# Head table and query weights reordered, and the last expert pass put on ungated rows

### Which function is being tuned?

```python
x = x + attn_a(layernorm(x))      # 16 heads of 64, one shared k/v head, 2 null keys, l2-normed q and k, causal
x = x + ffn(layernorm(x))
x = x + attn_b(layernorm(x))      # one head of 128, with biases, causal
x = x + ffn(layernorm(x))

def ffn(x):                       # 8 experts, top 2, hidden width 176
    scores = sigmoid(x @ gate_w.T)
    sel = top_k(scores + expert_bias, 2)
    h = square(relu(bf16((x * scores[sel]) @ w_up[sel].T)))      # bf16 inputs, the score on the input row
    routed = sum over the two of h @ w_down[sel].T               # bf16
    hs = square(relu(x @ shared_w_up.T))                         # f32
    return routed + hs @ shared_w_down.T
```

### What does the change do?

The head table loses its two 64-wide rows and keeps five columns; ScalarE's queue loads it first of all. The bound that those rows served now comes from the scaled column, turned into a row by one more transpose. The query weights come in three pieces (256, 256 and 512 columns), and `kvw` is issued after the first. GpSimd issues the load of `half` after its third power for the queries and not before the first.

The last expert pass is written anew as `last_experts`. The eight experts' up weights are copied by GpSimd, and their down weights by 24 SBUF-to-SBUF transfers of SyncE, into six groups that hold 32 hidden rows of four experts each, so that 6 groups of 512 columns cover 176 hidden rows of 8 experts (before: 4 units of 128 rows and 2 of 64, for two or four experts each, also 512 columns). The up products take the centred rows without gate (`z16`), relu and square follow, and then one multiplication by the squared gates, spread over the 32 rows of each expert (`g2`, four transposes in place of sixteen); the square of the reciprocal deviation is applied when the sum leaves PSUM, and x is divided by it beforehand (`xv`). GpSimd squares group 0, VectorE 1 to 4, ScalarE group 5 and the shared expert. The output is stored in two halves, by SyncE and ScalarE.

```diff
+ROWS = 32
+GROUPS = 6
...
-HEAD = [("qs", 1), ("ks", 1), ("gamma", 1), ("bq", 1), ("bk", 1), ("qs_row", DH), ("ks_row", DH)]
+HEAD = [("qs", 1), ("ks", 1), ("gamma", 1), ("bq", 1), ("bk", 1)]
...
-SPINS_START, SPINS_COPY, SPINS_QUERIES, SPINS_X, SPINS_HOP, SPINS_NORM, SPINS_EXP = 20, 10, 4, 3, 3, 3, 5
-SPINS_SIMS, SPINS_LATE = 14, 14
+SPINS_START, SPINS_COPY, SPINS_QUERIES, SPINS_X, SPINS_HOP, SPINS_NORM, SPINS_EXP = 17, 6, 4, 3, 3, 3, 5
+SPINS_SIMS, SPINS_LATE, SPINS_MEANS, SPINS_GATES, SPINS_DOWN = 14, 14, 4, 3, 4
...
-        s_ld_wq = [sem(f"load_wq{i}") for i in range(2)]
+        s_ld_wq = [sem(f"load_wq{i}") for i in range(3)]
...
+        sdn_rest = sb("sdn_rest", [P, DIM])
+        wup4, wdn4 = [sb(n, [P, GROUPS, 2, P], BF16) for n in ("wup4", "wdn4")]
...
+        up_banks = [two[:, 0], two[:, 1], ring[2], ring[3], two[:, 0], two[:, 1]]
+        row_banks = [ring[0], ring[3]]
...
             sp.dma_start(x[:], x_in.rearrange("(t p) d -> p t d", p=P)).then_inc(s_ld_x, 16)
-            sp.dma_start(wq[:, 0:512], wq_in[:, 0:512]).then_inc(s_ld_wq[0], 16)
-            sp.dma_start(head[:], head_in).then_inc(s_ld_head, 16)
+            sp.dma_start(wq[:, 0:256], wq_in[:, 0:256]).then_inc(s_ld_wq[0], 16)
             sp.dma_start(kvw[:], kvw_in).then_inc(s_ld_kvw, 16)
-            sp.dma_start(wq[:, 512:], wq_in[:, 512:]).then_inc(s_ld_wq[1], 16)
+            sp.dma_start(wq[:, 256:512], wq_in[:, 256:512]).then_inc(s_ld_wq[1], 16)
+            sp.dma_start(wq[:, 512:], wq_in[:, 512:]).then_inc(s_ld_wq[2], 16)
             sp.dma_start(wout[:], wout_in).then_inc(s_ld_wout, 16)
             sp.dma_start(late[:], late_in).then_inc(s_ld_late, 16)
...
             for t in range(TILES):
-                sp.wait_ge(s_x[t], 4)
-            sp.dma_start(out.rearrange("(t p) d -> p t d", p=P), x[:]).then_inc(s_stored, 16)
-            sp.wait_ge(s_stored, 16)
+                sp.dma_start(sdn_rest[t * DH:(t + 1) * DH, :], sdn_in[0:DH, 1, :]).then_inc(s_ld_sdn_rest, 16)
+            sp.wait_ge(s_ld_half, 16)
+            for a in range(4):
+                to = slice(a * ROWS, (a + 1) * ROWS)
+                for r in range(GROUPS):
+                    if r < 4:
+                        rows, chunks = slice(r * ROWS, (r + 1) * ROWS), slice(a, a + 5, 4)
+                    else:
+                        at = a % 2 * DH + (r - 4) * ROWS
+                        rows, chunks = slice(at, at + ROWS), slice(EXPERTS + a // 2, EXPERTS + a // 2 + 3, 2)
+                    sp.dma_start(wdn4[to, r], wdn[rows, chunks, :]).then_inc(s_l_down_weights, 16)
+            sp.wait_ge(s_x[LONG_FIRST[0]], 4)
+            sp.dma_start(out[P:SEQ, :], x[:, LONG_FIRST[0]]).then_inc(s_stored, 16)
+            sp.wait_ge(s_stored, TILES * 16)
...
-            pool.wait_ge(s_ld_wq[1], 16)
-            pool.dma_start(half[:], half_in).then_inc(s_ld_half, 16)
             query_norms(0)
             key_norms()
             query_norms(1)
             key_rstds()
             query_norms(2)
+            pool.wait_ge(s_ld_wq[2], 16)
+            pool.dma_start(half[:], half_in).then_inc(s_ld_half, 16)
...
+            def last_experts(order):
+                for i, t in enumerate(order):
+                    pool.wait_ge(s_tanh, TILES + i + 1)
+                    nc.gpsimd.tensor_scalar(score[:, t], th[:, t], -0.5, 0.5, ALU.mult, ALU.add).then_inc(s_score, 1)
+                pool.wait_ge(s_l_relu, 1)
+                nc.gpsimd.tensor_tensor(hs[:, 0], hl[:, 0], hl[:, 0], ALU.mult).then_inc(s_l_sq_pool, 1)
+
+            pool.wait_ge(s_ld_half, 16)
+            for weights, r0, n in ((wup, 0, 4), (wup_rest, 4, 2)):
+                for q in range(2):
+                    for_four = weights[:, 4 * q:4 * q + 4].rearrange("p a (r i) -> p r a i", i=ROWS)
+                    nc.gpsimd.tensor_copy(wup4[:, r0:r0 + n, q].rearrange("p r (a i) -> p r a i", i=ROWS), for_four).then_inc(s_l_up_weights, 1)
             norm_rstd(1)
...
-            experts(1)
+            last_experts(LONG_FIRST)
...
+            dve.wait_ge(s_ld_head, 16)
+            nc.vector.scalar_tensor_tensor(qk_scale[:], hd("qs"), SIM_SCALE, hd("ks"), op0=ALU.mult,
+                                           op1=ALU.mult).then_inc(s_qk_scale, 1)
             dve.wait_ge(s_xaT_psum, 2)
             dve.wait_ge(s_consts, 2)
             nc.vector.tensor_copy(xaT[:, NULLS:NULLS + SEQ], ring[3][:, 0:SEQ]).then_inc(s_xaT, 1)
-            dve.wait_ge(s_ld_head, 16)
-            nc.vector.scalar_tensor_tensor(qk_scale[:], hd("qs"), SIM_SCALE, hd("ks"), op0=ALU.mult,
-                                           op1=ALU.mult).then_inc(s_qk_scale, 1)
-            tt(bound[:], hd("qs_row"), hd("ks_row"), ALU.mult).then_inc(s_shift_chain, 1)
-
+            dve.wait_ge(s_qk_rows, 1)
+            nc.vector.tensor_reduce(bound_max[:, 0:1], tr[:, 0:DH], AX.X, ALU.max, apply_absolute_value=True).then_inc(s_shift_chain, 1)
             dve.wait_ge(s_shift_chain, 1)
-            nc.vector.tensor_reduce(bound_max[:, 0:1], bound[:], AX.X, ALU.max, apply_absolute_value=True).then_inc(s_shift_chain, 1)
+            ts(bound_max[:, 1:2], bound_max[:, 0:1], -1.0, EXP_ROOM, ALU.mult, ALU.add).then_inc(s_shift_chain, 1)
             dve.wait_ge(s_shift_chain, 2)
-            ts(bound_max[:, 1:2], bound_max[:, 0:1], -SIM_SCALE, EXP_ROOM, ALU.mult, ALU.add).then_inc(s_shift_chain, 1)
-            dve.wait_ge(s_shift_chain, 3)
             ts(shift[:], bound_max[:, 1:2], 0.0, None, ALU.min).then_inc(s_shift, 1)
...
-            experts(1, LONG_FIRST)
-            take_first(3)
+            def close(t):
+                dve.wait_ge(s_y_psum[t], 3)
+                dve.wait_ge(s_l_rstd2, 1)
+                ts(x[:, t], y_banks[3][t], rstd2r[:, t:t + 1], None, ALU.mult).then_inc(s_x[t], 1)
+
+            def last_experts(order):
+                stage = 3
+                norm_stats(stage, order)
+                dve.wait_ge(s_ve, stage)
+                nc.vector.reciprocal(rstd2r[:], ve[:]).then_inc(s_l_rstd2, 1)
+
+                done = TILES
+                dve.wait_ge(s_gate_sums, 1)
+                for i, t in enumerate(order):
+                    dve.wait_ge(s_l_logits, i + 1)
+                    nc.vector.scalar_tensor_tensor(centred[:, t], gate_sums[:], mv[:, t, 0:1], row_banks[t][:, P:P + EXPERTS],
+                                                   op0=ALU.mult, op1=ALU.subtract).then_inc(s_centred, 1)
+
+                dve.wait_ge(s_l_z_psum, 1)
+                nc.vector.tensor_copy(z16[:], ring[1][:, 0:SEQ]).then_inc(s_l_z16, 1)
+
+                dve.wait_ge(s_ebias, 1)
+                for i, t in enumerate(order):
+                    dve.wait_ge(s_tanh, done + i + 1)
+                    nc.vector.scalar_tensor_tensor(biased[:, t, 0:EXPERTS], th[:, t], -0.5, ebias_half[:, t], op0=ALU.mult,
+                                                   op1=ALU.add).then_inc(s_biased, 1)
+                dve.wait_ge(s_consts, 5)
+                for i, t in enumerate(order):
+                    dve.wait_ge(s_biased, done + i + 1)
+                    nc.vector.max(top[:, t, :], biased[:, t, :]).then_inc(s_top, 1)
+                for i, t in enumerate(order):
+                    dve.wait_ge(s_top, done + i + 1)
+                    nc.vector.match_replace(marked[:, t, :], top[:, t, :], biased[:, t, :], -LARGEST).then_inc(s_marked, 1)
+                dve.wait_ge(s_score, done + TILES)
+                for i, t in enumerate(order):
+                    dve.wait_ge(s_marked, done + i + 1)
+                    nc.vector.scalar_tensor_tensor(gate_w[:, t], marked[:, t, 0:EXPERTS], -LARGEST, score[:, t],
+                                                   op0=ALU.is_equal, op1=ALU.mult).then_inc(s_gate_w, 1)
+                first = order[0]
+                dve.wait_ge(s_gate_w, TILES + 1)
+                gate_rows = gate_w[:, first].unsqueeze(2).to_broadcast([P, EXPERTS, ROWS])
+                tt(gate_wide[:, first], gate_rows, gate_rows, ALU.mult).then_inc(s_l_wide_dve, 1)
+
+                def squared(r):
+                    tt(hs[:, r], hl[:, r], hl[:, r], ALU.mult).then_inc(s_l_sq_dve, 1)
+
+                def gated(first, count=1):
+                    rows = slice(first, first + count)
+                    tt(hg[:, rows], hs[:, rows], g2[:].unsqueeze(1).to_broadcast([P, count, 2 * SEQ]), ALU.mult).then_inc(s_l_gated, 1)
+
+                dve.wait_ge(s_l_up, 3)
+                ts(hl[:, 2], up_banks[2][:], 0.0, None, ALU.max).then_inc(s_l_relu_dve, 1)
+                dve.wait_ge(s_l_relu_dve, 1)
+                squared(2)
+                dve.wait_ge(s_l_relu, 2)
+                squared(1)
+                dve.wait_ge(s_l_g2, 1)
+                dve.wait_ge(s_l_sq_dve, 1)
+                gated(2)
+                dve.wait_ge(s_l_sq_pool, 1)
+                gated(0)
+                dve.wait_ge(s_l_sq_dve, 2)
+                gated(1)
+                dve.wait_ge(s_l_relu, 3)
+                squared(3)
```

(167 more changed lines are left out.)

### What does the profiler show before the change?

The page is one execution under the profiler, slowest core; times in us unless marked ns, Lnnn a source line. Parts: engine busy times, 40 slices in busy tenths (PEclk is TensorE's granted clock), DMA queues, the critical chain, the costliest instruction groups (busy, mean ns, idle before and its releaser), DMA issues.

```text
span 71.9 us, 1623 instructions; the slowest of 8 cores (70.1 to 71.9 us)
## 1 busy us (share of the span) xinstructions
PE 62.2 (87%) x611; PEld 50.5 (70%) x611; DVE 45.1 (63%) x151; ACT 31.2 (43%) x80; POOL 24.6 (34%) x56
## 2 busy tenths in 40 slices
PE   3996299949997979999999989999949999899950
PEld 2674299838685867897899867679737767597740
DVE  0062429699749599609553686997742658889920
ACT  5200232983782997950000334485213522529810
POOL 5300046899495712980000087100120004750000
PEclk9999999999999999999999999999999999999999
DMA  0948951996000000000000000000000000000002
GB/s 0 98 102 251 363 227 36 141 200 131 5 0 0 0 0 0 9 0 0 0 9 0 0 0 5 0 0 9 0 0 0 0 0 0 5 0 0 9 0 73
DMA packets 1704, 3.01 MB, mean 42 GB/s; under 512 B 160, under 2 KB 1056, under 8 KB 1696
## 3 DMA queue, kind: packets, MB, share of 16 engines
q1 hardware_dynamic: 1552, 2.05, 10.8%
q0 software_dynamic: 144, 0.85, 6.6%
HBM read 3.62 MB, written 0.13 MB: 52 GB/s over the span
## 4 chain that ended last, share of the span: by engine, by line
PE 68%; DMA 9%; ACT 7%; DVE 5%; issue 4%; POOL 2%; SPq 1%; DVEq 0%; ACTq 0%
PE ring L742 24%; PE two L742 19%; DMA head<-in_head 9%; PE yb L742 8%; PE ring L977 5%; PE tr L742 4%; PE tr L859 3%; ACT qsq L648 2%; PE ring L946 1%; ACT xT L702 1%; POOL rstd L269 1%; DVE centred L547 1%; DVE tT L553 1%; ACT p L669 1%; POOL p L294 1%
## 5 line engine op out<-in xcount | busy, mean ns | idle before, releaser
L742 PE MATMUL ring<-idle 128*128 128x256 bf16 x66 | 9.6, 303 | 1.1 <-DVE idle L373 1.1
L269 POOL TENSOR_TENSOR rstd<-ve,neghalf 128x2 f32<-128x2 f32 x3 | 2.1, 704 | 23.5 <-DVE ve L358 23.5
L742 PEld LDWEIGHTS ring<-idle 128*128 128x128 bf16 x66 | 7.1, 109 | 2.5 <-DVE idle L373 1.1
L742 PE MATMUL two<-vals,p 128*64 128x65 f32 x192 | 6.9, 225 | 0.2 <-POOL p L294 0.2
L283 POOL TENSOR_TENSOR rn<-ss,neghalf 128x8 f32<-128x8 f32 x4 | 6.6, 1646 | 0.8 <-DVE ss L445 0.6
L742 PEld LDWEIGHTS two<-vals,p 128*64 128x64 f32 x192 | 6.1, 137 | 0.9 <-issue 0.5
L669 ACT ACTIVATE p<-ring,shift 128x508 f32<-128x508 f32 x8 | 5.1, 684 | 3.7 <-PE ring L742 3.7
L742 PE MATMUL ring<-q,k_hi 128*128 128x508 f32 (+3 forms) x14 | 5.2, 381 | 1.0 <-issue 1.0
L294 POOL TENSOR_SCALAR_AFFINE_SELECT p<-p 128x128 f32<-128x128 f32 (+1 forms) x16 | 4.3, 294 | 5.0 <-ACT p L669 4.8
L713 ACT ACTIVATE hr<-two 128x512 bf16<-128x512 f32 x8 | 4.6, 596 | 3.0 <-PE two L742 2.8
L742 PE MATMUL ring<-q,k_lo 128*128 128x508 f32 (+3 forms) x14 | 4.9, 372 | 0.0
(11 more groups left out here) (192 smaller groups left out, 150.1 us busy)
## 6 DMA issues: line engine op xcount, KB each, us to landing
half<-in_half POOLq DMA_DIRECT2D x1, 832.0 KB, 8.1
wq<-in_wq SPq DMA_DIRECT2D x2, 256.0 KB, 6.1
wout<-in_wout SPq DMA_DIRECT2D x1, 512.0 KB, 7.5
late<-in_late SPq DMA_DIRECT2D x1, 396.0 KB, 8.0
kvw<-in_kvw SPq DMA_DIRECT2D x1, 129.5 KB, 6.5
x_sb<-in_x SPq DMA_DIRECT2D x1, 128.0 KB, 2.7
sdn<-in_sdn SPq DMA_DIRECT2D x1, 128.0 KB, 7.7
out<-x_sb SPq DMA_DIRECT2D x1, 128.0 KB, 1.9
```

The costliest lines, as they stand in the source:

```text
L269: nc.gpsimd.tensor_tensor(rstd[:], ve[:], neghalf[:, 0:TILES], ALU.pow).then_inc(s_rstd, 1)
L742: return nc.tensor.matmul(out_, lhsT, rhs, start=start, stop=stop, skip_group_check=True)
```

### What were the times without the change?

| what | value |
|---|---|
| time, median of 3 runs | 73.9 us (73.85 to 74.05) |
| the profiled execution | 73.7 us, its span on the slowest core 71.9 us |
| spans of the eight cores | 70.1 to 71.9 us |
| busy share of the span | PE 87%, PEld 70%, DVE 63%, ACT 43%, POOL 34% |
| busy PE, 0 to 8.6 us | 5.50 us |
| busy PE, 59 to 72 us | 9.94 us |
| granted TensorE clock | 1.00 in every stretch |
| DMA, issue to landing | x 2.7 us, head 6.3 us, kvw 6.5 us, out 1.9 us |
| packets | 1704, of these 160 under 512 bytes |

### Did it help?

Change in run time: -3.6%.

The changed kernel takes 71.49 us (median of 4 runs, 71.36 to 73.02), against 73.97 us for the kernel before in the same session. The ratio is 0.9644, with a 95% interval of 0.9579 to 0.9709: 2 to 3 us faster.

The account below looks back on a forecast made before the run. The prediction took the start (first projection waiting for the head table) and the last expert pass (ScalarE setting its length) to lie on the path that sets the end: 73.9 − 1.8 − 0.6 = 71.5 us, between 70.7 and 72.4 us.

Parts of the forecast that it names:

- fewer idle products: Start, on TensorE: named with the 0.47 us scaling as letting the first projection start near 6.1 us; no size of its own.
- The table leaves the path: Start: head table, small and first on its own queue, lands like x (2.7 us), before the transposes end near 5.5 us.
- The size of the start's gain: Start of the kernel: 1.8 us was put as the gain that reaches the queries' chain.
- near 6.1 us: Start: the first projection could begin then instead of at 8.57 us; first query-weight piece, taken at 6.3 us, bounds it next.
- Nothing given back in the middle: Behind the queries' chain, up to the last pass: nothing is altered, so no change in time was forecast.
- The last pass: Last expert pass: gates ready at 62.6 us as before, copies out of PSUM ending at 69.0 instead of 69.58 us, 0.6 us less.
- ScalarE's work behind the gates: Last pass: ScalarE sets the length with relus, copies and squares, 5.4 us behind the gates, so 68.0 us.
- What came behind it: Last pass, after ScalarE: one gated product (0.4), the last down products (0.3) and the copy (0.3), ending at 69.0 us.
- The halved store lands as the whole one did: End of the kernel: the output stored in halves lands about as the whole store did; no gain or loss was put on it.
- The sum: Whole kernel: 73.9 − 1.8 (start) − 0.6 (last pass) = 71.5 us.
- The way to a slower kernel: kvw and second query piece no earlier, start gives 0.5 us, ScalarE's and VectorE's chain costs 1 us more: 74.4 us; slower 0.04.
- the 7.8 us of the forecast: Start: landing of kvw, which the keys need, at some 7.8 us instead of 8.7 us, with about a third less ahead.

### Why was the prediction right in sum and wrong in two of its terms?

The main cause of the gain: at the start of the kernel the slowest core's TensorE no longer waits for the head table. Before, the scaling that feeds its first query product started at 8.04 us, when the table landed; now the first query product of the slowest core comes at 7.34 us instead of 8.57 us. With the start alone changed (table, pieces of the weights, fewer idle products) the kernel took 72.18 us against 73.81 us (ratio 0.9757, 0.9664 to 0.985), and that product came at 7.32 us. The second part is the last expert pass, 10.90 us before and 10.04 us after on every core; with it alone changed the kernel took 73.0 us (0.995, 0.9898 to 1.0003).

- **The table leaves the path: right.** Before, it landed 3.6 to 6.3 us after its issue, depending on the core, and the slowest core waited longest. On ScalarE's queue it lands in 1.9 to 2.4 us (2.3 to 3.1 us in the run with the start alone changed). What counts is how much lies ahead of it: at five columns but behind a 256 KB piece it took up to 5.4 us, the first product of the slowest core came at 8.49 us, and the ratio was 0.9789 (0.9678 to 0.99, which overlaps the changed kernel's 0.9579 to 0.9709); behind a 128 KB piece on the same SyncE queue it took at most 3.8 us and the kernel 71.33 us, as good as the changed one. So on SyncE's queue the smaller piece ahead is enough for a table of five columns. Whether ScalarE's queue would be enough beside the old 256 KB piece, and whether the old width would do harm now, was not tried. The Trainium skill, "DMA: Bandwidth & Descriptors", section "Queues, rings and completion order", has each DMA engine take turns between the queues it has work for; the 2.1 us beside SyncE's loads agree with that.
- **The table is not the whole of the start's gain: a term that the forecast did not part.** It spoke of "fewer idle products" and gave them no price. Before, only four of the eight cores waited for the scaled rows, the two slowest among them. On the next one, at 7.76 us, the rows were ready at 6.85 us and ten idle products ran until then. An estimate from these rows: with the early table alone the slowest core would have started at some 7.8 us, 0.8 us of the 1.23 us, and the other 0.4 us would come of the idle products, 17 and 6 instead of 20 and 10. No run has the early table with the old idle products. The reverse was run: with the fewer idle products but a late table the slowest core's first product came at 8.49 us, so they alone do not bring the gain.
- **The size of the start's gain: 1.8 us forecast, 1.23 us measured in the profiled executions.** The step that failed is the first product "near 6.1 us", held at most by its weights to 6.3 us. On the slowest core no weights were waited for: they landed by 5.6 us. There x was taken up at 3.87 us and not at 3.49 us, the four transposes took 1.08 us where core 0's took 0.63 us, and six idle products stood until 7.3 us though the scaled rows were ready at 6.47 us. The forecast took TensorE's times of before from one core whose rate had risen by then. Without the six idle products the slowest first product came at 6.54 us, in one execution. The Trainium skill, "TensorE: Matmul & The Clock Gate", section "What's actually happening", says that the array starts at 1.2 GHz and that the moment of the rise differs between runs; the first 17 idle products of 256 columns took 3.81 us, 0.22 us each, which is that level, and the cores left it at different points, some within these idle products (3.45 us for the 17 on the earliest), some in the transposes, some in the idle products behind them. The granted clock in the profile reads 1.00 all the while.
- **Nothing given back in the middle: right.** From the first query product to the last pass it was 50.11 us before and 50.02 us after on the slowest core (49.99 to 50.64 and 50.02 to 50.63 us over the eight), though `half` was issued at 16.86 us on GpSimd, the masks and powers share that engine, and 24 small copies ran.
- **The last pass: 0.6 us forecast, 0.86 us measured, by a path priced wrongly twice.** ScalarE's work behind the gates was put at 0.62 us for each relu and for the copy of the spread gates, 5.4 us in all. An activation does last 0.60 us, but they start 0.48 to 0.52 us apart (61.74, 62.26, 62.74 us): they overlap, and ScalarE was done 4.56 us after the gates. What came behind it was put at 1.0 us and took 1.71 us, since the last gated product waited for ScalarE's square and TensorE then finished the shared expert's last down products (until 66.44 us) ahead of the last group. And the gates were ready 3.77 us after the rows instead of 3.93 us, which the forecast had left at zero.
- **Why the pass is shorter: not said in the forecast.** It named what ended the pass and not what had been taken out of its way. It is the order: the up products and the first relu run while the gates are being found, 0.92 us ahead of them, where before the first up products came 1.48 us behind them. With one wait that holds them for the gates the pass took 11.01 us, longer than the old one, and the kernel 72.18 us (0.9772, 0.9664 to 0.9879).
- **The halved store lands as the whole one did: right.** From the last copy to the kernel's time it was 4.12 us before and 4.14 us after.
- **The sum.** 71.5 us was forecast and 71.49 us measured. That is partly luck: in the profiled executions the start was taken 0.57 us too large and the pass 0.26 us too small, and the two gains make 2.09 us where the times differ by 2.16 us. The medians of separate executions differ by 2.48 us, and the interval of the run with the start alone changed, 1.5 to 3.4% or 1.1 to 2.5 us, holds both 1.23 and 1.8 us. How late the table lands on the worst core changes from one execution to the next (6.3 us in the profiled one, 6.9 us and a first product at 9.26 us in one with the old start and the new pass), and this is the likely reason for the rest; with one trace of each kernel it is not shown.
- **The way to a slower kernel** (kvw and the second piece of the weights no earlier, and a new chain 1 us longer) did not come about: kvw landed at 5.8 us instead of 8.7 us, earlier too than the 7.8 us of the forecast.

### What carries over to other kernels?

A small table that the first product needs should have little ahead of it: cut the first piece of the weights to what the first product uses, or give the table's load another queue beside it. Both were seen here with a table of 2.5 KB and a first piece of 128 KB. Idle products that keep TensorE busy should be over when the first useful product can start, on the slowest core too. Where all cores must finish, read the slowest core's start and not a typical one. And where a factor can be applied behind a relu and a square, the products need not wait for it: that order, and not the fewer instructions, shortened the pass.

### What did the runs show of the hardware?

- The landing of the 66.5 KB table behind a 256 KB load differs between the cores of one execution by up to 3.4 us (3.6 to 6.3 us in the kernel before, 3.5 to 6.9 us in the one with the last pass alone changed); at 2.5 KB and first on its own queue by 0.5 to 0.8 us (1.9 to 2.4 and 2.3 to 3.1 us). The kernel's time then follows the worst core.
- With the table on ScalarE's queue x came later and less evenly than with the table in SyncE's line behind 128 KB: VectorE took up x at 3.18 to 3.87 us on the cores of the changed kernel, and at 3.00 to 3.12 us in the other. But the kernel before, with nothing on ScalarE's queue and 256 KB behind x, had 2.84 to 3.58 us, so the table is not the only thing that can delay x. On the slowest core of the changed kernel the transposes stood 0.32 us for the rows made from x; the two kernels' times, 71.49 and 71.33 us, show no cost. The Trainium skill, "DMA: Bandwidth & Descriptors", section "Issuing engines are not separate DMA queues", says that loads issued by different engines interleave on the same 16 DMA engines, which fits.
- At the start, TensorE stays at the slower rate longer on some cores than on others, with the same instructions: six idle products took 0.82 us on core 0 and 1.17 us on core 3, four transposes 0.63 and 1.08 us. What sets the moment for a core stays open.
